# Path weights scaled by broadcast factor rows instead of transposed, with the start and the end of the kernel reordered

### What does this kernel compute?

```
x = cond(x)                                   # W, plus a rank-16 adapter of the batch
h = (cos(ph) + sin(ph)) * sigmoid(x @ amp_w + amp_b),  ph = pi * tanh(x @ ph_w + ph_b)
for l in range(2):
    h = layer_norm(h + (h @ ent_w[l] + ent_b[l]) @ ent_pw[l] + ent_pb[l])
    mod = cos(phase[l]) + sin(phase[l])                       # 2 paths x 512 features
    t = einsum('bsd,pdf->pbsf', h, path_w[l]) + path_b[l]
    h = layer_norm(h + sum over the 2 paths of t * mod[:, None, None, :])
out = x0 + h
```

### Which lines change?

- The path weights come untransposed. `mod` lies on 16 columns of `trig_col`; TensorE transposes these once (after layer 0's step `MOD_STEP` = 5), ScalarE copies the result to SBUF (`mod_turn`), SP writes it to DRAM (8 KB, `mod_pool`) and reads it back as rows broadcast to all partitions (`mod_row`, 2 x 1024 columns on 128 partitions, 1 MB). `path_mix` multiplies a whole slot by these rows, adds the halves and adds the identity to the diagonal block, all on VectorE. ScalarE's scaling, POOL's diagonal adds and TensorE's 32 transposes are gone. The tile of a path stage is made from SBUF.
- The identity in the folds uses a rounded copy, `ident_r`, made on POOL.
- The warming multiplies `ones`, set on VectorE as its first instruction, 9 times instead of 11.
- Spreads 0 and 1 move from layer 1's steps 11 and 12 to 13 and 14. Spread 2 (the bias of stage 3) is two passes with rounded rows, which VectorE makes in `bias_centre`, and stands directly behind the first norm product; `last_rows` moves ahead too.
- In batch 0 two of VectorE's four `x_low` move ahead of the first `z_low`, and POOL's residual adds wait for the products of stage 1.
- In the last tile the product is made in two halves of 256 columns. Tiles 0 and 1 are scaled as a pair on VectorE, multiplied out by ScalarE (`scale_out`) and added by POOL; VectorE's order for tiles 2 and 3 is new.

```diff
-        WARM = 11
+        WARM = 9
-        SPREAD_STEP = {11: 0, 12: 1}
+        SPREAD_STEP = {13: 0, 14: 1}
...
 # SP
+                if g == FT - 2:
+                    sp.wait_ge(mod_turned, 1)
+                    sp.dma_start(mod_pool, mod_t).then_inc(rows_out, 16)
+                if g == FT:
+                    sp.wait_ge(llo, KT)
+                    sp.wait_ge(rows_out, 16)
+                    sp.dma_start(mod_row, mod_pool.rearrange("(l c) p -> l (c p)", l=L).partition_broadcast(P)).then_inc(
+                        rows_in, 16)
...
 # POOL
-            own.inc(nc.gpsimd.memset(ones[:, :], 1.0), pool)
+            pool.wait_ge(ones_set, 1)
...
+            nc.gpsimd.tensor_tensor(ident_r[:, :], ident[:, :], ident[:, :], ALU.mult).then_inc(const_done, 1)
...
-            for l in range(L):
-                for j in range(KT):
-                    pool.wait_ge(path_mixed, l * KT + j + 1)
-                    diagonal = path_t[:, j, j * P:(j + 1) * P]
-                    nc.gpsimd.tensor_tensor(diagonal, diagonal, ident[:, :], ALU.add).then_inc(path_ready, 1)
...
+                if b == 0:
+                    pool.wait_ge(y_mm, y_at[0, 1, NT - 1])
...
+                if not with_next:
+                    for n, i in enumerate(POOL_OUT):
+                        pool.wait_ge(scaled, n + 1)
+                        nc.gpsimd.tensor_tensor(res_tile(b, i), res_tile(b, i), turn[i], ALU.add).then_inc(pool_out, 1)
...
 # ScalarE, the end
+                    token_square(b, 0)
+                    token_square(b, 1)
+                    root_last(b, 0, 2, eps_sum)
+                    scale_out(0)
+                    token_square(b, 2)
+                    root_last(b, 2, 1, eps_sum)
+                    half_square(0)
+                    scale_out(1)
+                    half_square(1)
+                    act.wait_ge(half_set, 1)
+                    root_last(b, 3, 1, half_eps)
...
 # VectorE
+            nc.vector.memset(ones[:, :], 1.0).then_inc(ones_set, 1)
...
-                dve.wait_ge(path_scaled, l * KT + j + 1)
-                if j == 0:
-                    if l:
-                        dve.wait_ge(path_mm, KT)
-                nc.vector.scalar_tensor_tensor(path_t[:, j, :], slot[:, D:2 * D], trig_col[:, 0, c:c + 1],
-                                               slot[:, 0:D], ALU.mult, ALU.add).then_inc(path_mixed, 1)
+                diagonal = path_t[:, j, j * P:(j + 1) * P]
+                dve.wait_ge(raw_in[g % RING], raw_value(g))
+                dve.wait_ge(rows_in, 16)
+                own.inc(nc.vector.tensor_tensor(slot, slot, mod_row[:, l, :], ALU.mult), dve)
+                if l:
+                    dve.wait_ge(stage_done, KT + j + 1)
+                own.inc(nc.vector.tensor_tensor(path_t[:, j, :], slot[:, 0:D], slot[:, D:2 * D], ALU.add), dve)
+                nc.vector.tensor_tensor(diagonal, diagonal, ident[:, :], ALU.add).then_inc(path_mixed, 1)
...
+                if st == STAGES - 1:
+                    dve.wait_ge(y_mm, y_at[0, 0, NT - 1])
+                    own.inc(nc.vector.tensor_scalar(row_h, bias[:, st, :], negmean[:, c], None, ALU.add), dve)
+                    nc.vector.scalar_tensor_tensor(row_l, bias[:, st, :], negmean[:, c], row_h.bitcast(F32),
+                                                   ALU.add, ALU.subtract).then_inc(bias_done, 1)
+                    return
...
-                    for i in range(NT):
+                    for i in range(NT - 1):
                         token_out(b, i)
                         if i == 0:
                             gain_out(b - 1, 3)
                             finish_out(b - 1, 3)
                         gain_last(b, i)
-                        if i == 2:
-                            finish_last(b, 0)
-                            scale_last(b, 2)
-                    finish_last(b, 1)
+                        if i == 1:
+                            scale_pair()
+                    token_half(0)
+                    gain_half(0)
+                    half_add()
+                    token_half(1)
+                    scale_last(b, 2)
+                    gain_half(1)
                     scale_last(b, 3)
                     finish_last(b, 3)
                     finish_last(b, 2)
...
 # TensorE
-                        nc.tensor.matmul(bank[first_bank + m][:, s], ident[:, :], ident[:, :], start=False,
+                        nc.tensor.matmul(bank[first_bank + m][:, s], ident_r[:, :], ident_r[:, :], start=False,
                                          stop=False)
...
-            pe.wait_ge(const_done, 1)
+            pe.wait_ge(ones_set, 1)
             for n in range(WARM):
-                nc.tensor.matmul(bank[0][:, 0:P], ident[:, :], ident[:, :], start=n == 0, stop=n == WARM - 1)
+                nc.tensor.matmul(bank[0][:, 0:P], ones[:, :], ones[:, :], start=n == 0, stop=n == WARM - 1)
...
+                if k == MOD_STEP:
+                    pe.wait_ge(mod_done, 1)
+                    pe.wait_ge(q_lo, 2)
+                    nc.tensor.transpose(bank[1][0:2 * L * KT, 0:P], trig_col[:, 0, :], ident[:, :]).then_inc(mod_mm, 1)
...
-                if k in PATH_STEP:
-                    path_turn(PATH_STEP[k])
...
-                    last = nc.tensor.matmul(spread_bank(n)[:, :], ones[:, :], bias[:, st, :], start=True, stop=True)
+                    nc.tensor.matmul(spread_bank(n)[:, :], ones_r[:, :], row_h, start=True, stop=False)
+                    last = nc.tensor.matmul(spread_bank(n)[:, :], ones_r[:, :], row_l, start=False, stop=True)
...
+            def last_product():
+                src_h, src_l = stage_features(B - 1)[0][STAGES - 1], stage_features(B - 1)[1][STAGES - 1]
+                s = slice((NT - 1) * P, NT * P)
+                for h, c in enumerate(HALVES):
+                    pe.wait_ge(v_done, v_at[B - 2, STAGES - 1, 1] if h == 0 else v_at[B - 1, STAGES - 2, NT - 1])
+                    dst = (bank[0] if h == 0 else bank[Y_BANK + NT - 1])[:, HALVES[0]]
+                    for k in range(KT):
+                        w_h, w_l = stage_h[:, STAGES - 1, k, c], stage_l[:, STAGES - 1, k, c]
+                        passes = ((src_h[:, k, s], w_h), (src_h[:, k, s], w_l), (src_l[:, k, s], w_h))
+                        for p, (a, v) in enumerate(passes):
+                            last = nc.tensor.matmul(dst, a, v, start=k == 0 and p == 0, stop=k == KT - 1 and p == 2)
+                    last.then_inc(y_mm if h else half_mm, 1)
...
                         norm_product(b, st)
+                        if b == st == 0:
+                            spread_bias(2)
```

More of the change, by code:

```diff
@@ L246, in build @@
         rooted = sem("rooted")
+        ones_set = sem("ones_set")
+        pair_set = sem("pair_set")
+        scaled = sem("scaled")
+        pool_out = sem("pool_out")
+        half_mm = sem("half_mm")
+        half_out = sem("half_out")
+        half_squared = sem("half_squared")
+        half_set = sem("half_set")
         STEPS = []
@@ L1124, in newton @@
                                                        ALU.mult, ALU.mult), dve)
-                own.inc(nc.vector.scalar_tensor_tensor(rstd[:, c], corr[:, c], 1.5 * math.sqrt(D), root[:, c],
-                                                       ALU.add, ALU.mult), dve)
+                last = nc.vector.scalar_tensor_tensor(rstd[:, c], corr[:, c], 1.5 * math.sqrt(D), root[:, c],
+                                                      ALU.add, ALU.mult)
+                if done is None:
+                    own.inc(last, dve)
+                else:
+                    last.then_inc(done, 1)
             def carried_last(b):
@@ L1168, in gain_last, with scale_pair, token_half @@
                 nc.vector.tensor_tensor(turn[i], work[:, i, :], gb[:, 0, :], ALU.mult).then_inc(gained, 1)
+            def scale_pair():
+                c = slice(3 * NT, 3 * NT + 2)
+                dve.wait_ge(rooted, 2)
+                newton(c, sumsq[:, c], D * EPS, pair_set)
+            def token_half(h):
+                n, c = 3 * NT + NT - 1, HALVES[h]
+                if h == 0:
+                    dve.wait_ge(half_mm, 1)
+                else:
+                    dve.wait_ge(y_mm, y_at[B - 1, STAGES - 1, NT - 1])
+                dve.wait_ge(squared, (B - 1) * 12 + 2 * KT + NT)
+                dve.wait_ge(zlo, (B - 1) * 12 + 2 * KT + NT)
+                source = bank[0] if h == 0 else bank[Y_BANK + NT - 1]
+                nc.vector.scalar_tensor_tensor(work[:, NT - 1, c], source[:, HALVES[0]], rstd[:, n - NT:n - NT + 1],
+                                               bias[:, STAGES - 1, c], ALU.mult, ALU.add).then_inc(
+                    v_done if h else half_out, 1)
@@ new lines, in gain_half, with half_add @@
+            def gain_half(h):
+                c = HALVES[h]
+                if h == 0:
+                    dve.wait_ge(half_out, 1)
+                    dve.wait_ge(out_done, (B - 2) * NT + NT)
+                else:
```

(19 more changed lines are left out.)

120 lines of the change are left out of this document (71 added, 49 removed).

### What does the profiler show before the change?

The page is one execution under the profiler, slowest core; times in us unless marked ns, Lnnn a source line. Parts: engine busy times, 40 slices in busy tenths (PEclk is TensorE's granted clock), DMA queues, the critical chain, the costliest instruction groups (busy, mean ns, idle before and its releaser), DMA issues.

```text
span 423.4 us, 5242 instructions
## 1 busy us (share of the span) xinstructions
PE 413.1 (98%) x1864; PEld 339.5 (80%) x1864; DVE 288.6 (68%) x422; ACT 249.0 (59%) x405; POOL 76.9 (18%) x131
## 2 busy tenths in 40 slices
PE   8999999999999999999999999999999999999992
PEld 7888887888888887778888788888878888877881
DVE  5776896685389768683748746566847376478865
ACT  6736553596894777665836447664644866444421
POOL 3260000030012230000026040004431002710121
PEclk9999999999999999999999999999999999999997
DMA  7773566484356222000001410000140001101002
GB/s 264 275 297 103 185 238 194 151 284 164 99 168 205 100 101 100 0 2 0 2 26 50 177 73 0 2 0 26 54 144 2 1 1 19 81 2 50 25 27 99
DMA packets 12846, 40.12 MB, mean 95 GB/s; under 512 B 2322, under 2 KB 2322, under 8 KB 11796
## 3 DMA queue, kind: packets, MB, share of 16 engines
q1 hardware_dynamic: 12820, 39.78, 27.2%
HBM read 34.53 MB, written 5.24 MB: 94 GB/s over the span
## 4 chain that ended last, share of the span: by engine, by line
PE 91%; DVE 4%; ACT 2%; issue 2%; POOL 1%; DVEq 0%; POOLq 0%
PE bank L1450 36%; PE bank L1298 25%; PE bank L1377 19%; PE bank L1345 2%; PE bank L1381 2%; PE bank L1285 1%; DVE work L1066 1%; PE bank L1307 1%; PE bank L1357 1%; PE bank L1472 1%; PE bank L1319 1%; PE bank L1405 1%; PE bank L1469 1%; DVE raw L1161 0%; ACT h_h L756 0%
## 5 line engine op out<-in xcount | busy, mean ns | idle before, releaser
L1377 PE MATMUL bank<-x_h,mb_h 128*128 128x512 f32 x128 | 50.3, 393 | 0.0
L1450 PE MATMUL bank<-h_h,stage_h 128*128 128x512 f32 x128 | 50.2, 392 | 0.0
L1377 PE MATMUL bank<-x_l,mb_h 128*128 128x512 f32 x128 | 49.9, 389 | 0.0
L1377 PE MATMUL bank<-x_h,mb_l 128*128 128x512 f32 x128 | 49.8, 389 | 0.0
L1450 PE MATMUL bank<-h_h,stage_l 128*128 128x512 f32 x128 | 49.8, 389 | 0.0
L1450 PE MATMUL bank<-h_l,stage_h 128*128 128x512 f32 x128 | 49.8, 389 | 0.0
L509 POOL TENSOR_TENSOR corr<-var,newton_a 128x2 f32<-128x2 f32 (+2 forms) x12 | 8.0, 669 | 140.3 <-DVE var L1136 139.6
L1377 PEld LDWEIGHTS bank<-x_h,mb_h 128*128 128x128 f32 x128 | 24.0, 188 | 5.4 <-issue 0.2
L1377 PEld LDWEIGHTS bank<-x_h,mb_l 128*128 128x128 f32 x128 | 24.0, 188 | 5.2 <-issue 0.2
L1450 PEld LDWEIGHTS bank<-h_h,stage_h 128*128 128x128 f32 x128 | 24.0, 188 | 5.2 <-issue 0.2
L1450 PEld LDWEIGHTS bank<-h_l,stage_h 128*128 128x128 f32 x128 | 24.0, 188 | 5.2 <-issue 0.2
(11 more groups left out here) (241 smaller groups left out, 1075.9 us busy)
## 6 DMA issues: line engine op xcount, KB each, us to landing
raw<-in_ent SPq DMA_DIRECT2D x24, 512.0 KB, 4.3
work<-in_ent SPq DMA_DIRECT2D x8, 512.0 KB, 4.4
raw<-in_path SPq DMA_DIRECT2D x6, 512.0 KB, 4.0
raw<-in_xr SPq DMA_DIRECT2D x3, 1024.0 KB, 4.8
out<-raw SPq DMA_DIRECT2D x12, 256.0 KB, 2.5
fold<-in_ap SPq DMA_DIRECT2D x8, 256.0 KB, 5.2
amp<-in_xt SPq DMA_DIRECT2D x2, 1024.0 KB, 5.2
path_t<-in_xt SPq DMA_DIRECT2D x2, 1024.0 KB, 5.8
```

Of the source, the lines that this page charges most:

```text
L1377: nc.tensor.matmul(dst, a[:, k, c], v[:, k, :], start=k == 0 and n == 0, stop=False)
L1450: last = nc.tensor.matmul(dst, a, v, start=k == 0 and p == 0, stop=k == KT - 1 and p == 2)
```

### How fast was the old version?

| | |
|---|---|
| median of 3 runs | 426.24 us (426.0 to 426.33) |
| the profiled execution | 425.3 us |
| its span, first to last instruction | 423.4 us |
| TensorE busy | 98% |
| VectorE busy | 68% |
| ScalarE busy | 59% |
| POOL busy | 18% |
| mean granted TensorE clock | 0.994 |
| DMA, mean over the span | 95 GB/s |

### What was expected?

TensorE, busy 98% of the span, was taken as the bound, so its removed instructions count as time. The terms summed to -5.04 us: profiled time 420.3, median 421.2 us; range 419.9 to 422.6 for forecast and first rival.

### What happened to the run time?

New time over old: 0.9902, so faster.

The changed kernel takes **421.65 us** (median of 4 runs, 421.47 to 422.3), the kernel before 426.12 in the same comparison (4 runs, 425.64 to 426.33): ratio 0.9902, 95% interval 0.9888 to 0.9916, 4.5 us faster. The profiled execution took 421.47 us with a span of 419.7, that is 3.8 and 3.7 us less than the profiled execution of before.

A forecast was written before the change was run, and what follows sets the result against it.

The forecast's parts named there:

- the first rival: End of kernel: POOL's add of tile 1 holds tile 2's small steps for 1.3 us; end +0.1, time 421.7; chance 0.20.
- turns: Layers' path weights: 32 TensorE transposes in eight groups go, all of it counting as time; -3.76 us.
- factor rows' transpose, with the rest of layer 0: Layer 0: one more TensorE transpose, for the factor rows, at an instruction's floor; +0.11 us.
- identity: Folds: eight full-precision pairs become eight single rounded instructions, 0.11 instead of 0.22 us each; -0.88 us.
- spread itself: Stage 3 bias, behind the first norm product: 0.86 us goes and two passes of 0.227 come; -0.41 us.
- wait behind the norm product: Batch 0, first norm product: TensorE then waits for VectorE's bias rows; +0.8 us, between 0.4 and 1.5.
- start: Warming: TensorE starts at 1.0, first real product at 5.06 instead of 5.67; -0.6 us if the clock is up.
- halves: Last tile: 24 half products at 0.11 to 0.12 us each instead of 12 at 0.227; +0.1 us.
- behind TensorE's end: VectorE's tail after TensorE's last product: -1.15 us, cut to -0.4 as POOL's block falls only partly on critical instructions.
- The doubt about the clock: Start: rival that the first twelve real products run at 0.43 us each, 2.4 us lost, 423.6 us; chance 0.10.
- Layer 1's cover: Step 13: the low part's lead of 10.7 us keeps some 2 to 3 us after longer mixes; nothing charged.
- POOL's adds moved: Batch 0: residual adds move from 145.6 to about 180 us, beside stage 1's tiles, which have room; nothing charged.

The follow-up runs named there:

- the run with the full form: Changed kernel with the full-precision identity back in the folds, eight pairs instead of eight single instructions: 422.47 us, one run.
- the late spread: Changed kernel with the stage 3 bias's spread moved behind the first stage 1 product of batch 0: 420.55 us, ratio 0.9886 to the kernel before.
- undoing one and shifting another: Changed kernel with the old kernel's end restored and the stage 3 bias's spread one stage product later: 419.95 us, ratio 0.9861 to the kernel before.

### Why was the prediction right or wrong?

The time of 421.65 lies in the range and 0.45 us above the forecast; it is close to the 421.7 of the first rival. That it came so close to the forecast is partly luck. The sum was -5.04 us against the profiled execution of before, and there -3.8 was measured, 1.2 less. The prediction added the sum to a median 0.94 us above that execution; the changed kernel's median lies only 0.18 above its own. By the prediction's own terms, measured in the profile against its profile of before:

| term | predicted | measured |
|---|---|---|
| turns | -3.76 | -3.66 |
| factor rows' transpose, with the rest of layer 0 | +0.11 | +0.16 |
| identity | -0.88 | -0.88 |
| spread itself | -0.41 | -0.41 |
| wait behind the norm product | +0.8 | +0.94 |
| start | -0.6 | -0.43 |
| halves | +0.1 | +0.14 |
| behind TensorE's end | -0.4 | +0.39 |
| sum | -5.04 | -3.75 (VectorE's end: -3.77) |

- **Turns, identity, spread**: right, each a count of instructions times a duration of the chain. For the identity no row of before existed; the floor was the right end to take, and the run with the full form gave it back.
- **The wait**: right in place, cause and nearly in size, and the late spread took it away for 0.96 us. The prediction priced it and left it at that; a wait which serves nothing can be moved.
- **The start**: the step that failed a little is "can start at 5.06": `mb_h` came 0.12 later, and 0.05 went in the pace. The doubt about the clock deserved more than its 0.10: in eight of the eleven starts with 9 warming products it rose late, but only about the first four real products ran slow, not twelve, so its price was 0.35 to 0.9 us and not 2.4. Over these eleven the second group began at 8.22 us in the middle (7.81 to 8.94), 0.28 earlier than the one start seen of before.
- **The end** is the failed step: "only part of the block will fall on the critical instructions". Two blocks fell on them, tile 2's gain (0.69 to 1.75) and a small step (0.16 to 1.24), and 1.67 of their 2.14 us reached the end: -0.4 was forecast, +0.39 measured. The first rival, that POOL holds the whole end, was the true one, and its place was right (the small steps of tile 2), yet it counted one of two; its +0.1 was +0.39. Without adds the tail was 3.55, near the 3.7 of the listed instructions. The rule cited from the Trainium skill, page "SBUF — State Buffer", section "Who interferes with whom", agrees with the trace in both directions: the engine that comes second stands until the other's instruction has ended, 1.1 us for VectorE, 0.48 for POOL.
- **Layer 1's cover**: "some 2 to 3 us" beside 2.9 at step 13, so nothing was rightly charged. The figure was not really worked out: 10.7 less 5.6 less 5 leaves 0.1, with the 1.5 of waiting 1.6, and the rest was put down to POOL's collisions without a price. And the tighter place lay behind, at the seam (1.5 us). The prediction said of x_low's new order "nothing is charged"; right, and it hides that the old order would have cost 0.47.
- **POOL's adds moved**: the charge of nothing at the new place was right (VectorE's instructions stretched to 1.8 us beside them, and no TensorE wait followed). Missed was what the move is for: at the old place the adds cost 3.4 us in the changed kernel, in part because the change itself had turned bias steps that read PSUM into ones that read two SBUF tiles.

What stays open is what sets the moment at which TensorE's pace rises, 4.1 to 7.1 us in these profiles, and whether more warming moves it. The Trainium skill, page "TensorE: Matmul & The Clock Gate", section "Part 1: The HAM clock gate (the "warmup" mystery)", says that it varies from run to run of one kernel; the starts of the eleven profiles with the same nine warming products agree. Open too are what the halves of the last tile are worth by themselves, and how much of the 3.4 us of POOL's adds the bias steps' source accounts for.

### What carries over to other kernels?

When an operand moves from PSUM to SBUF, ask again which POOL instruction runs beside its reader: a step that took 0.74 us beside POOL's adds becomes one that can be held (1.78), and the same holds for work moved onto POOL next to a tail of small VectorE steps. A product whose result nobody needs soon belongs behind the next independent group, not directly behind the operands' last writer; that was worth 1 us for moving one call. Where several small edits come in one change, measure the parts against each other: here undoing one and shifting another gave 2 us more than the whole did.

### What had not been expected of the hardware

- A VectorE instruction of a single column with two SBUF operands was held by a POOL add as long as one of 512 columns: 0.16 to 1.24 us, beside 0.69 to 1.75.
- The longest waits of TensorE cost more than themselves: behind those of 2.43 and 2.7 us the granted clock fell to the lower level (0.50, 1.2 GHz) for eight products, another 1.7 and 1.5 us; behind 1.35 us (twelve products in 2.8 us) and 1.2 us (eight in 1.9 us) it did not.
- Starts of the same code differ by 0.8 us in the pace of the first four products alone (4.91 to 8.59 from first product to second group in one run, 4.93 to 7.81 in another).
